# Graph attention and experts: dense products in two parts beside two groups' edges, last layers on fp32

## The edit

Four things are changed together. (1) The norms' products and the experts' get separate step counters and separate PSUM bank pairs, and separate transposed inputs (actT, rowT) and row buffers (xa, xb). (2) The experts' chain is spread over slots 19 to 55 of a count that goes on into the next group, so while the edges of group s+2 run, the norms of s+1 and the first half of its experts and the second half of the experts of s run; two bodies without edges end the loop. (3) The last layer l3 takes ScalarE's fp32 output and fp32 weights, one fp32 matmul in place of three fp16 ones; ScalarE's fp16 copy and VectorE's subtraction for l2 go. (4) The banks of a pair are released one at a time, and an output half of l1 and l2 is finished before the other.

```diff
+HALVES = 2 * BS
 CHAIN = [f"l{n + 1}_{t - n}" for t in range(NX + 2) for n in range(3) if 0 <= t - n < NX]
-WHEN = {"attnT": 4, "o": 6, "up_0": 9, "up_1": 10, "down": 13, "rowsT": 16, "route": 18, "l1_0": 18, "l1_1": 19, "mixT": 20,
-        "l2_0": 21, "l1_2": 22, "l2_1": 23, "l3_0": 24, "bo_0": 24}
-for _n, _x in enumerate(CHAIN[6:]):
-    WHEN[_x] = 25 + _n * 14 // 18
-    if _n == 1:
-        WHEN["bo_1"] = WHEN[_x]
-PRODUCTS = list(WHEN)
-EXPERTS = [x for x in PRODUCTS if x[0] == "l"]
+WHEN = {"attnT": 4, "o": 6, "up_0": 9, "up_1": 10, "down": 13, "rowsT": 16, "route": 18}
+NORMS = list(WHEN)
+WHEN.update({x: 19 + n * 38 // len(CHAIN) for n, x in enumerate(CHAIN)})
+WHEN.update({"mixT": 21, "bo_0": 23, "bo_1": 24})
+EXPERTS = sorted((x for x in WHEN if x not in NORMS), key=lambda x: WHEN[x])
+PRODUCTS = sorted(WHEN, key=lambda x: WHEN[x])
...
+class Both:
+    def __init__(self, sems, of):
+        self.norms = Steps(sems[0], [x for p in NORMS for x in of[p]])
+        self.experts = Steps(sems[1], [x for p in EXPERTS for x in of[p]])
+    def of(self, name):
+        return self.norms if name in self.norms.names else self.experts
+    def at(self, s, name):
+        return self.of(name).sem, self.of(name).at(s, name)
+    def sem(self, p):
+        return self.norms.sem if p in NORMS else self.experts.sem
...
+                        sp.dma_start(k["w3"](n), a["Wo"][n].rearrange("(k p) o -> p k o", p=128)).then_inc(last_loaded, 16)
+                sp.wait_ge(last_loaded, 16 * NX)
...
+        w3 = lambda e: we[:, e, 2].rearrange("p k l o -> p (k l o)").bitcast(F32).rearrange("p (k o) -> p k o", k=KC)
...
+        norm_bank, expert_bank, mix_bank = t["psum"][:, 6:8, :], t["psum"][:, 4:6, :], t["psum"][:, 0, :]
+        bank_of = lambda p: norm_bank if p in NORMS else expert_bank if p in CHAIN else mix_bank
...
-        def schedule(s, edges_step, product, late):
-            for b in range(BS):
-                for half in range(2):
-                    if edges_step:
-                        edges_step(b, half)
-                    if product:
-                        for p in PRODUCTS:
-                            if WHEN[p] + late == 2 * b + half:
-                                product(s, p)
         def stream(eng, edges_step, product, late):
+            def body(edges, now, old):
+                for slot in range(HALVES):
+                    if edges is not None:
+                        edges_step(edges, slot // 2, slot % 2)
+                    for p in PRODUCTS:
+                        if WHEN[p] + late == slot and now is not None:
+                            product(now, p)
+                        elif WHEN[p] + late == slot + HALVES and old is not None:
+                            product(old, p)
             if general:
                 with eng.Fori(0, NS) as i:
-                    schedule(i, None, product, late)
+                    for p in PRODUCTS:
+                        product(i, p)
                 return
-            schedule(None, lambda b, h: edges_step(0, b, h), None, late)
-            with eng.Fori(0, NS - 2) as i:
-                schedule(i, lambda b, h: edges_step(i + 1, b, h), product, late)
-            schedule(NS - 2, lambda b, h: edges_step(NS - 1, b, h), product, late)
+            body(0, None, None)
+            body(1, 0, None)
+            with eng.Fori(0, NS - 3) as i:
+                body(i + 2, i + 1, i)
+            body(NS - 1, NS - 2, NS - 3)
             for b in range(2):
                 for half in range(2):
                     edges_step(NS, b, half)
-            schedule(NS - 1, None, product, late)
+            body(None, NS - 1, NS - 2)
+            body(None, None, NS - 1)
...
+                            i = v.activation(wide_of(p)[:, m], bk[:, m, 0:TT], ACT.Relu, scale=scale, bias=bias)
+                            if p[:2] != "l2":
+                                i = v.activation(parts_of(p)[:, 0, m], bk[:, m, 0:TT], ACT.Relu, scale=scale, bias=bias)
+                            inc(i)
...
-                    elif p[:2] == "l2":
-                        for m in range(KC):
-                            wait(AC, f"{p}_{m}")
-                            inc(v.tensor_tensor(parts_of(p)[:, 1, m], wide_of(p)[:, m], parts_of(p)[:, 0, m], ALU.subtract))
...
+                    def free(bank):
+                        if last is None:
+                            if bank == 0:
+                                st = DV.norms if p in NORMS else DV.experts
+                                e.wait_ge(st.sem, st.before(s))
+                        elif p not in CHAIN:
+                            if bank == 0:
+                                wait(*TAKEN[last])
+                        elif last[:2] == "l3":
+                            wait(DV, f"{last}_add{bank}")
+                        else:
+                            wait(AC, f"{last}_{bank}")
...
+                        for mm in range(KC):
+                            free(mm)
+                            for k in range(KC):
                                 m = parts3(bk[:, mm, 0:TT], lambda pw: w(k, pw, m0 + mm), lambda pa: x(k, pa),
                                            k == 0, k == KC - 1)
...
-                        wait(DV, f"l2_{ex}_lo1")
+                        wait(AC, f"l2_{ex}_1")
                         for g in range(TG):
+                            if g % 2 == 0:
+                                free(g // 2)
                             for k in range(KC):
-                                m = parts3(bk[0:GN, g // 2, (g % 2) * D:(g % 2 + 1) * D],
-                                           lambda pa: parts_of(f"l2_{ex}")[:, pa, k, g * GN:(g + 1) * GN],
-                                           lambda pw: we[:, ex, 2, k, pw, :], k == 0, k == KC - 1)
-                    m.then_inc(PE.sem, 1)
+                                m = e.matmul(bk[0:GN, g // 2, (g % 2) * D:(g % 2 + 1) * D],
+                                             wide_of(f"l2_{ex}")[:, k, g * GN:(g + 1) * GN], w3(ex)[:, k, :],
+                                             start=(k == 0), stop=(k == KC - 1))
```

More of the change, by code:

```diff
@@ L1326, in attend @@
         attn = sb("attn", [GN, TG, D], F32)
-        xt = sb("x_tile", [GN, TG, D], F32)
+        xa = sb("x_tile", [GN, TG, D], F32)
+        xb = sb("x_sum", [GN, TG, D], F32)
         actT = sb("actT", [128, 2, KC, TT], F16)
[L1329 to L1333, removed]
+        rowT = sb("rowT", [128, 2, KC, TT], F16)
+        wide_space = sb("wide", [128, TG * D], F32)
+        wide = wide_space[:, 0:KC * TT].rearrange("p (m t) -> p m t", m=KC)
+        rows = wide_space[0:GN].rearrange("p (g d) -> p g d", g=TG)
+        wideb = sb("wide_experts", [128, 3, KC, TT], F32)
+        upper = sb("up_parts", [128, 2, 2, KC, TT], F16)
+        parts = sb("parts", [128, 2, 2, KC, TT], F16)
         mT = sb("mix_parts", [128, 2, GN], F16)
@@ L1353, in attend @@
         x_loaded, stored, ticks = sem("x_loaded"), sem("out_stored"), sem("ticks2")
[L1354 to L1357, removed]
+        two = lambda n: (sem(n + "_norm_steps"), sem(n + "_expert_steps"))
+        PE, AC, DV, PO = (Both(two(n), of) for n, of in (("tensor", {p: [p] for p in PRODUCTS}), ("scalar", ACT_OF),
+                                                         ("vector", DVE_OF), ("pool", POOL_OF)))
@@ L1365, in attend @@
         TAKEN = {"attnT": (DV, "attnT_lo"), "o": (AC, "o_out"), "up_0": (AC, "up_0_1"), "up_1": (AC, "up_1_1"),
                  "down": (DV, "x1"), "rowsT": (DV, "rowsT_lo"), "route": (DV, "logit"), "mixT": (DV, "mixT_lo"),
[L1367 to L1371, removed]
+                 "bo_0": (DV, "bo_0_add1"), "bo_1": (DV, "bo_1_add1")}
@@ L1372, in attend @@
+        LOW = {x: DV if x == "o" else PO for x in PRODUCTS}
+        adds = [p + "_add1" for p in EXPERTS if p[:2] in ("l3", "bo")]
         CW, CQ = RK, 2
         def wide_of(p):
-            n = 0 if p[:2] == "l1" or p == "up_0" else 2
-            return wide[:, n:n + 2, :]
+            if p[:2] == "up":
+                return wide[:]
+            return wideb[:, 0 if p[:2] == "l1" else 1 + int(p[3:]) % 2]
         def parts_of(p):
             if p[:2] == "up":
-                return parts[:, int(p[3])]
@@ L1440, in load_graph, with load_rows, store_rows @@
                                      ).then_inc(q_loaded[k % 2], 16)
-                def ffn_rows(s, graphs):
-                    if general:
-                        sp.wait_ge(PE.sem, PE.before(s))
+                def load_rows(s):
+                    if not (isinstance(s, int) and s == 0):
+                        if general:
+                            sp.wait_ge(DV.experts.sem, DV.experts.before(s))
+                        else:
+                            sp.wait_ge(*DV.at(s - 1, "bo_1_add1"))
+                        sp.sem_inc(ticks)
+                    sp.dma_start(xa[:], a["x"][bass.ds(s * TT, TT), :].rearrange("(g p) d -> p g d", p=GN)).then_inc(x_loaded, 16)
```

(110 more changed lines are left out.)

109 lines of the change are left out of this document (52 added, 57 removed).

## The program it belongs to

```python
# attention over edges (h is the layer norm of x)
hn = graph_norm(h, gn1_w, gn1_b, gn1_ms)
Q, K, V = (rel_graph_conv(hn, src, dst, etype, ...) for q, k, v)
score = jnp.sum(K[src] * Q[dst], axis=-1, keepdims=True)
score = jnp.exp(jnp.clip(score / np.sqrt(dh), -10.0, 10.0))
wV = jax.ops.segment_sum(score * V[src], dst, num_segments=N)
z = jax.ops.segment_sum(score, dst, num_segments=N)
attn = (wV / (z + 1e-06)).reshape(N, D)
# dense part ("norms" below)
h1 = attn @ O_w + O_b
h2 = graph_norm(h1, gn2_w, gn2_b, gn2_ms)
x = x + jax.nn.relu(h2 @ ffn1_w + ffn1_b) @ ffn2_w + ffn2_b
# experts, on the layer norm of the new x
w = jax.nn.softmax(feat @ Wr + br, axis=-1)
h = jax.nn.relu(_bn(jnp.einsum('bfd,edh->bfeh', x, W1) + b1, g1, be1, m1, v1))
h = jax.nn.relu(_bn(jnp.einsum('bfeh,ehk->bfek', h, W2) + b2, g2, be2, m2, v2))
y = jnp.einsum('bfeh,ehd->bfed', h, Wo) + bo
x = x + jnp.einsum('bfed,fe->bfd', y, w)
```

## The kernel as it stood

| what | before |
|---|---|
| median of 3 runs | 3101.28 us |
| profiled execution, time and span | 3102.97 us, 3101.4 us |
| TensorE busy | 2431.1 us (78%), 15289 matmuls |
| VectorE busy | 1837.9 us (59%) |
| ScalarE busy | 1018.2 us (33%) |
| GpSimd busy | 1923.6 us (62%) |
| mean granted TensorE clock | 0.889 of full |

### One profiled run, no edit

The page is one execution under the profiler, slowest core; times in us unless marked ns, Lnnn a source line. Parts: engine busy times, 40 slices in busy tenths (PEclk is TensorE's granted clock), DMA queues, the critical chain, the costliest instruction groups (busy, mean ns, idle before and its releaser), DMA issues.

```text
span 3101.4 us, 47269 instructions
## 1 busy us (share of the span) xinstructions
PE 2431.1 (78%) x15289; PEld 1757.3 (57%) x15289; DVE 1837.9 (59%) x3753; ACT 1018.2 (33%) x1946; POOL 1923.6 (62%) x1945
## 2 busy tenths in 40 slices
PE   3642389898999898963678787979797979797967
PEld 1110378777777777752456565656465656565644
DVE  1778423333333333326787878787878787878743
ACT  1322111111111111112145454545363636353535
POOL 1330477777777777735766676767676767677702
PEclk9665599999999999986789898989898989898989
DMA  5323344444444444436755555555546464655400
GB/s 128 100 72 123 100 120 120 120 120 119 119 119 120 124 119 119 120 118 208 227 152 161 154 160 160 154 164 148 171 140 183 128 182 135 180 144 178 136 15 8
DMA packets 177396, 416.40 MB, mean 134 GB/s; under 512 B 34148, under 2 KB 86492, under 8 KB 176862
## 3 DMA queue, kind: packets, MB, share of 16 engines
q0 software_dynamic: 105792, 315.51, 35.1%
q1 hardware_dynamic: 60556, 78.30, 8.1%
q10 hardware_dynamic: 10946, 21.49, 2.5%
HBM read 382.28 MB, written 34.11 MB: 134 GB/s over the span
## 4 chain that ended last, share of the span: by engine, by line
PE 33%; DVE 11%; issue 5%; ACT 2%; DMA 1%; POOL 1%; DVEq 0%; ACTq 0%; POOLq 0%
PE banks L1789 22%; PE banks L1773 9%; DVE kv_rows L1598 2%; PE banks L1761 2%; DVE score_raw L1631 2%; DMA kv_rows<-kv_table,kv_stage 1%; DVE prod L1624 1%; DVE x_tile L1742 1%; POOL kv_rows L1479 1%; DVE wide L1688 1%; ACT parts L1566 1%; ACT wide L1565 1%; DVE st L1660 0%; PE banks L1811 0%; DVE wide L1713 0%
## 5 line engine op out<-in xcount | busy, mean ns | idle before, releaser
L1479 POOL DMA_INDIRECT kv_rows<-kv_table,kv_stage x800 | 852.6, 1066 | 295.7 <-issue 211.7
L688 POOL DMA_INDIRECT rows<-hn_table,src_stage x800 | 760.0, 950 | 356.1 <-issue 240.3
L807 PE MATMUL banks<-w_parts,agg 128*125 128x384 f16 x4320 | 757.1, 333 | 0.0
L807 PEld LDWEIGHTS banks<-w_parts,agg 128*125 128x125 f16 x4320 | 587.3, 140 | 110.8
L1773 PE MATMUL banks<-kv_rows,hot_node 128*125 128x264 f32 x1600 | 443.9, 425 | 125.8 <-DVE kv_rows L1598 116.4
L745 DVE TENSOR_TENSOR agg<-banks,agg 128x450 f16<-128x450 f32 x200 | 125.3, 627 | 588.5 <-ACT agg L705 588.5
L1773 PEld LDWEIGHTS banks<-kv_rows,hot_node 128*125 128x125 f32 x1600 | 319.0, 207 | 210.2 <-issue 143.4
L1498 POOL TENSOR_TENSOR parts<-wide,parts 128x500 f16<-128x500 f32 x200 | 243.2, 1227 | 301.7 <-ACT parts L1566 301.0
L705 ACT ACTIVATE agg<-banks 128x450 f16<-128x450 f32 x200 | 111.9, 559 | 722.1 <-PE banks L793 718.0
L1565 ACT ACTIVATE wide<-banks,bn_bias,bn_scale 128x500 f32<-128x500 f32 x320 | 245.1, 766 | 231.7 <-PE banks L1789 227.3
L793 PE MATMUL banks<-hot,rows 128*128 128x108 f16 (+2 forms) x3200 | 216.7, 223 | 110.0 <-DMA rows<-hn_table,src_stage 99.3
(11 more groups left out here) (210 smaller groups left out, 2348.2 us busy)
## 6 DMA issues: line engine op xcount, KB each, us to landing
loc_rows<-node_in_window SPq DMA_DIRECT2D x40, 640.0 KB, 5.8
rows<-hn_table,src_stage POOLq DMA_INDIRECT x800, 3.7
kv_rows<-kv_table,kv_stage POOLq DMA_INDIRECT x800, 3.8
kv_table<-kvo SPq DMA_DIRECT2D x40, 250.0 KB
relation_weights<-res ACTq DMA_DIRECT2D x12, 576.0 KB
bases<-relation_weights ACTq DMA_DIRECT2D x9, 768.0 KB, 9.5
x_in<-in_x SPq DMA_DIRECT2D x20, 250.0 KB
hn_table<-hl SPq DMA_DIRECT2D x20, 250.0 KB
```

The costliest lines, as they stand in the source:

```text
L688: p.indirect_dma_start(out=rows[b % RING][:, k, :], out_offset=None, in_=t["tab"], in_offset=bass.IndirectOffsetOnAxis(ap=stage[q][:, col: ...
L807: m = e.matmul(cps[g % 2][h][0:GN, 0:HC], agg[g % 2][:, pa, kc, r, :], w[:, r, kc, pw, h * HC:(h + 1) * HC], start=(first == 0), stop=(fir ...
L1479: p.indirect_dma_start(out=kv[b % RK][:, k, :], out_offset=None, in_=t["kv"], in_offset=bass.IndirectOffsetOnAxis(ap=stage[h][:, col:col + ...
```

## Measured

The kernel needs nearly the same time, 0.38% more.

The changed kernel takes 3111.88 us (median of 20 runs, 3105.91 to 3125.15) against 3101.21 us (20 runs): a ratio of 1.0038, 95% interval 1.0027 to 1.0049. It is 0.4% slower where 1.7% faster was forecast. The profiled execution spans 3110.2 us, 8.8 us more than before.

What follows compares the result with a forecast made beforehand. TensorE was taken as the fullest engine, with 135 + 11 - 4 + 12 = 154 us per group. Eight full bodies gain 54 us, the second body 26, the tail loses 25: 55 us less, 3048 us, range 2985 to 3125.

Steps and rivals of the forecast that it cites:

- TensorE is the fullest engine: Where the change acts, TensorE is 84% busy: about 135 us of work and 26 us idle per group, mostly ending on VectorE.
- The idle time falls from 26 to 12 us per body: In full bodies, experts fill TensorE during the norms: idle time 26 to about 12 us, a group 160.7 to 154 us.
- The fp32 last layers add 11 us of TensorE work per group: Last layers go from 22.4 to 33.6 us per group on TensorE; a higher granted clock is worth 4 us.
- That price as one term of a sum: The fp32 layers' 11 us per group simply added to TensorE's work: 135 + 11 - 4 + 12 = 154 us.
- The second body, with half of the experts, gains 26 us: The second body carries only half of the experts and takes about 135 us, 26 us less.
- The tail grows by 25 us: The tail, about 129 us, also holds half of the group before, about 35 us, partly absorbed by idle time: 25 us more.
- The strongest way to the other side: Edges' waits on VectorE stay and 11 us come on top, 110 us in all: about 3210 us; slower by over 0.5%: 0.21.

## Looking back

### Why the prediction was wrong

The loop is read here in bodies, one for the 20 blocks of edges of a group: two at the start, seven whole ones, a last one. The first ten blocks of a body are the norms' half, the other ten the experts'. What follows the last edge product is the tail. For every block TensorE looks up the edges' queries (a look-up, behind VectorE's product of the block before) and later adds the edges' values up per node (the sums, behind VectorE's weighting of the rows).

The main cause of the outcome is the tail. There the last group's experts run alone, and the change had given the experts one pair of PSUM banks where they had alternated between two. TensorE had to wait after every layer for its bank to be emptied, 3.6 us per expert, and an expert took 12.7 us instead of 8.2. The fp32 layers are not the cause: with the last layers put back on fp16 pairs and one bank pair kept, an expert still took 12.5 us. With both pairs given back to the last group alone, the kernel took 3078.96 us instead of 3111.88 (before: 3101.21); its tail fell from 194.1 to 163.0 us, and an expert took 8.5 us. These 31 to 33 us are half of the 64 us between the forecast of 3048 us and the measurement, and they alone turn a gain into a loss. The Trainium skill (Perfetto Trace Analysis, Identifying Performance Opportunities) reads the same gap that repeats on the engine that should be saturated as a possible lack of SBUF or PSUM for the next tile; the trace agrees, with the same three gaps, 1.61, 0.95 and 1.05 us, after every expert's layers. The Trainium skill (PSUM — Partial Sum Buffer, PSUM bank collisions raise a hardware error) says that two engines must not access the same bank within the same partition in the same cycle, so that the wait for a bank cannot simply be dropped; no run here shows a collision.

Step by step:

- TensorE is the fullest engine, and most of its idle time ends on VectorE, while the norms run: right. One body was idle 20.6 us of 69.8 in the norms' half and 4.5 us of 88.8 in the other. The length of a body was put at 160.7 us from the loads of the rows; from the edges' products it was 158.8.
- The idle time falls from 26 to 12 us per body, as experts fill TensorE during the norms, so that a body takes 154 us: this step failed too, by its size. The idle time fell from 25.1 to 18.6 us, a body from 158.8 to 156.8. Over the last eight bodies the gain was 18 us, not 54, and this is the second half of the miss. TensorE's waits on VectorE ahead of the edges' look-up did not shrink at all, 74.0 us in seven bodies before and 76.9 after; those ahead of the edges' sums fell from 73.1 to 39.6 us, and those ahead of dense products from 28.7 to 12.4. What would shorten the rest is open: a second bank pair for the experts in the experts' half left a body at 157.5 us, edge rows gathered a block earlier at 157.2, and VectorE's sums over the experts cut by 8.2 us per group, the rest of the terms left out, gave 1.5 us. None of these is the bound alone.
- The fp32 last layers add 11 us of TensorE work per group, of which a higher clock gives back 4: mis-sized. The last layers took 30.2 us per group instead of 22.4, 7.8 us more. The forecast had priced them by the mean of the edges' fp32 products, half of which run in the norms' half, at a granted clock of 0.83: 262 ns for an instruction of 256 columns, where it took 236 ns. The granted clock rose as foreseen, over the seven bodies from 0.92 to 0.95; other work gave back about 3 us, 2.7 of them the edges' sums, so that TensorE's busy time per body rose by 4.6 us; it rose by 5.0 us with these layers alone in the kernel before. By the Trainium skill (FP8 and Floating Point Precision, TensorE Precision Notes) a true fp32 matmul makes four passes through the array. The trace agrees: at a granted clock of 1.00 four fp32 products of 264 columns took 1.78 us to the start of what follows, 1.69 ns per column, and twelve fp16 products of 500 columns 2.53 us, 0.42 ns per column, a fourth of it.
- That price as one term of a sum, whatever the schedule around it: not borne out. In the kernel before, the fp32 layers alone cost 30 us (3133.07 us); in the new schedule they save 31 us, since with fp16 pairs there the kernel took 3142.89 us. The pairs cost less on TensorE, but ScalarE wrote twice before it released a bank and VectorE had the subtractions, and TensorE's idle time per body was 27.8 us against 18.6. By the waits in seven bodies, 31 us more came ahead of dense products, mostly on ScalarE, and 42 us more ahead of the edges' sums, on VectorE; those ahead of the look-up fell by 30 us. No run took only one of the two away.
- The second body, with half of the experts, gains 26 us: right in its cause, and nearly in its size. It went from 160.2 to 138.7 us, 21.5 us less. The first body, which holds no dense product in either kernel, was 4.0 us shorter in the profile after, 109.4 against 113.4 us, and makes the two together 25.5 us. That is no gain of the change: with only the fp32 layers put into the kernel before, it took 108.0 us.
- The tail grows by 25 us for the half of the experts that moved there: this step failed. It grew by 51.9 us, as the forecast had left out the bank pair. With both bank pairs it grows by 20.8 us. That this is near 25 is in part luck, as it also holds the fp32 layers, for which the forecast's tail had no term: alone in the kernel before they made the tail 10.9 us longer. The missing pair could be read beforehand: the kernel before gives the products of the chain its two pairs in turn (PAIR[x] = n % 2), and the diff gives the whole chain the one expert_bank.
- The strongest way to the other side was said to be edges that wait on VectorE as before, with the fp32 work on top. The time did end on the other side, inside the stated range of 2985 to 3125 us, but not by this way: in the bodies the idle time fell and they became shorter. Half of its premise held, as the waits ahead of the look-up stayed.

Four things were changed at once. The bank pair and the fp32 layers were taken back alone; the new spread of the experts over the slots and the release of banks one at a time were not, so how they share in the 2.0 us per body is not shown.

### What to carry to other kernels

When buffers are divided among stages so that they can overlap, price the stretches where one stage runs alone: there its share of the buffers is the limit, and the idle share of the others is of no use. Here the bodies hardly noticed the missing pair (TensorE waited 1.8 us per body ahead of dense products, and a second pair in the experts' half left a body at 157.5 us against 156.8) and the tail paid 31 us for it. The price of a slower but shorter-chained operation should not be taken in the old schedule alone: the same fp32 layers cost 30 us in the kernel before and saved 31 us in the changed one.

### What was not expected of the hardware

A long wait of TensorE can cost twice, as the work behind it may run at the lower clock. In the norms' half of a body before, the four fp32 products of a block of edges took 1.94 us, then, after a wait of 6.10 us, 3.85 us, and a little later 1.94 us again:

```profile
2224.37 1.94 PE L1773 MATMUL banks<-kv_rows,hot_node 128*125 128x264 f32 x8
...
2232.85 3.85 PE L1773 MATMUL banks<-kv_rows,hot_node 128*125 128x264 f32 x8 [6.10 <-DVE kv_rows L1598]
...
2238.25 1.94 PE L1773 MATMUL banks<-kv_rows,hot_node 128*125 128x264 f32 x8
```

The granted clock was 1.00, 0.50 and 1.00 in the three, the levels of 2.4, 1.2 and 2.4 GHz. That half as a whole ran at 0.83 with TensorE busy 49.22 of 69.80 us, and at 0.90 once experts filled it to 74.96 of 89.00 us. The idle share alone does not decide it: in the tail of the changed kernel TensorE was idle for 22.6 of 80 us, in waits of at most 1.6 us, and the granted clock stayed at 1.00 (length; busy PE, PEld, DVE, ACT, POOL; granted clock; DMA share; GB/s):

```profile
3000.00:3080.00 80.00, 57.43 (x255) 30.60 (x255) 10.73 (x24) 30.35 (x45) 18.14 (x16) 1.00 0.00 1
```

The edges' fp32 products of all groups, unchanged in number and shape, took 421.4 us busy instead of 443.9 on the pages of the two kernels, 22.5 us less, which offsets part of the 78 us that the fp32 layers add.
